# Experts' tiles in plain order with the empty ones last, passed by short products of TensorE, and output products two places behind

**Profiler page.** One profiled execution on the slowest core, in us unless ns is written; L12 is line 12 of the kernel. 1 busy time (PEld: TensorE's weight loads), 2 busy tenths in 40 slices (PEclk: granted clock), 3 DMA queues, 4 the chain that ended last, 5 costly groups with the idle time before them and its releaser, 6 DMA issues. The chain is left out here.

```text
span 1425.2 us, 33236 instructions
## 1 busy us (share of the span) xinstructions
PE 1260.9 (88%) x9024; PEld 611.2 (43%) x9024; DVE 1053.2 (74%) x1944; ACT 1127.8 (79%) x4586; POOL 335.5 (24%) x365
## 2 busy tenths in 40 slices
PE   5199999989999998999998999998789899885798
PEld 3133333334333334433333433333345555563575
DVE  6198888888888887888888888888664746573332
ACT  1299999999999999999999999999575756551221
POOL 3022222222222221222221222222013315042211
PEclk9599999999999999999999999999999999997899
DMA  6945543545444553435543355434240000322100
GB/s 144 184 79 78 79 74 59 78 66 77 63 72 72 78 72 60 74 63 78 81 74 60 59 80 78 63 59 74 77 171 8 0 7 29 132 108 71 43 27 13
DMA packets 71210, 102.05 MB, mean 72 GB/s; under 512 B 8604, under 2 KB 61473, under 8 KB 68832
## 3 DMA queue, kind: packets, MB, share of 16 engines
q1 hardware_dynamic: 69216, 96.33, 37.2%
q0 software_dynamic: 1920, 4.99, 1.3%
HBM read 44.66 MB, written 4.06 MB: 34 GB/s over the span
## 5 line engine op out<-in xcount | busy, mean ns | idle before, releaser
L320 ACT ACTIVATE pj<-ps,nmax 128x256 f32<-128x256 f32 x2048 | 932.9, 1084 | 53.4 <-DVE nmax L511 53.3
L320 ACT ACTIVATION_READ_ACCUMULATOR pj<-ps,nmax 128x1 f32 x2048 | 878.6, 819 | 0.0
L511 DVE TENSOR_REDUCE nmax<-ps 128x2 f32<-128x512 f32 x1024 | 688.0, 687 | 143.8 <-PE ps L354 136.2
L354 PE MATMUL ps<-q_stacked,ks 96*128 (+1 forms) x2048 | 403.0, 279 | 93.9 <-ACT pj L320 29.9
L354 PEld LDWEIGHTS ps<-q_stacked,ks 96*128 96x128 bf16 x2048 | 132.2, 97 | 486.3 <-ACT pj L320 356.4
L364 PE MATMUL po<-pj,vs 128*32 128x256 f32 x4096 | 324.0, 391 | 4.7 <-POOL vs L280 4.7
L280 POOL TENSOR_TENSOR vs<-pj,inv 128x256 f32<-128x256 f32 x128 | 79.3, 620 | 630.4 <-DVE inv L517 608.9
L338 PE MATMUL pp<-cT,wk 128*128 128x256 f32 x512 | 159.0, 395 | 10.2 <-DMA bv<-bv_dram 9.7
L343 PE MATMUL pp<-wv,cT 128*128 128x256 f32 x512 | 154.8, 385 | 0.0
L364 PEld LDWEIGHTS po<-pj,vs 128*32 128x32 f32 x4096 | 82.5, 108 | 110.4 <-issue 97.6
L728 POOL TENSOR_TENSOR spr<-spr,sinv 128x512 f32<-128x512 f32 x64 | 66.5, 1039 | 184.4 <-DVE sinv L986 184.4
(11 more groups left out here) (152 smaller groups left out, 1004.1 us busy)
## 6 DMA issues: line engine op xcount, KB each, us to landing
ks<-kp SPq DMA_DIRECT2D x384, 128.0 KB, 4.6
cT<-ctxT_dram SPq DMA_DIRECT2D x32, 512.0 KB, 3.4
fc<-fc_dram SPq DMA_DIRECT2D x8, 1024.0 KB, 12.7
pj<-pj_dram SPq DMA_DIRECT2D x2, 2048.0 KB, 8.2
q_stacked<-qp SPq DMA_DIRECT2D x12, 256.0 KB, 14.1
pj<-wqkv_dram SPq DMA_DIRECT2D x1, 3072.0 KB, 31.5
pj<-pj_dram SPq DMA_DIRECT2D x1, 3072.0 KB, 10.0
x<-x_dram SPq DMA_DIRECT2D x1, 1024.0 KB, 5.8
```

The source lines that it names most:

```text
L320: last = nc.scalar.activation(pr[:, par, h, :], ps[:, (2 * g + half) % SRING, i, :], ACT.Exp, bias=nmax[:, par, h:h + 1], accum_out=total[ ...
L354: mm = nc.tensor.matmul(ps[:, local % SRING, i, :], ks[:, parity, h, P * (jt % JC):P * (jt % JC + 1)], sb["q"][:, h, bass.ds(q0, T)], star ...
L511: nc.vector.tensor_reduce(nmax[:, jt % 2, 2 * hp:2 * hp + 2], ps[:, local % SRING, :, :], AX.X, ALU.max, negate=True).then_inc(max_ready, 1)
```

**Old kernel.**

| | us |
|---|---|
| median of 3 runs (lowest to highest) | 1429.57 (1428.87 to 1429.67) |
| the profiled execution's own time | 1427.05 |
| its span in the trace | 1425.2 |
| TensorE (PE) busy | 1260.9 (88%) |
| ScalarE (ACT) busy | 1127.8 (79%) |
| VectorE (DVE) busy | 1053.2 (74%) |

**Reference program.**

```python
def _L0_ffn_ref(x, router_w, expert_fc, expert_proj):
    B, T, D, E = (4, 256, 256, 8)
    HD = 4 * D
    logits = jnp.einsum('btd,ed->bte', x, router_w)
    probs = jax.nn.softmax(logits, axis=-1)
    expert_ids = jnp.argmax(probs, axis=-1)
    mask = jax.nn.one_hot(expert_ids, E, dtype=x.dtype)
    h = jnp.einsum('btd,edh->ebth', x, expert_fc)
    h = jnp.square(jax.nn.relu(h))
    out_e = jnp.einsum('ebth,edh->ebtd', h, expert_proj)
    output = jnp.einsum('ebtd,bte->btd', out_e, mask)
    return output
...
x = x + _L0_xattn_ref(_layernorm(x, axis=-1), ctx_1024, ctx_1024, ...)
x = x + _L0_attn_ref(_layernorm(x, axis=-1), ...)
x = x + _L0_ffn_ref(_layernorm(x, axis=-1), ...)
```

**Patch.** The order is made plain, so the empty tiles stand at places 12, 13 and 14. For an empty tile, TensorE now skips `turn_hidden` too, and each skipped group is stood for by one small product of constants into an unused part of PSUM, which raises the group's semaphore in the order of TensorE's queue. The waits move inside the branch for filled tiles, and each group loads its expert number anew. The loop of TensorE and VectorE is written with `output` and its sum two places behind, at the top of a place, where they were one place behind at its end. ScalarE's relu of the first half moves ahead of two copies, and a few waits of an engine on its own earlier work are added.

```diff
@@ -1163,18 +1163,20 @@
                 nc.scalar.activation(rl[:, half, :], bank[:, HID + half, :], ACT.Relu).then_inc(h_relu, 1)
 
             def copy_low(i):
+                act.wait_ge(ht_low, i)
                 act.wait_ge(ht_ready, 2 * i + 1)
                 nc.scalar.copy(hT[:, 0:HT // 2, :], bank[:, HTB, :].rearrange("p (a t) -> p a t", t=P))\
                     .then_inc(ht_low, 1)
 
             copy_rows(0)
             for i in range(SLOT_TILES + 1):
+                if i < SLOT_TILES:
+                    relu(i, 0)
                 if i > 0:
                     copy_low(i - 1)
                 if i < LAST:
                     copy_rows(i + 1)
                 if i < SLOT_TILES:
-                    relu(i, 0)
                     relu(i, 1)
 
         @block.tensor
@@ -1243,63 +1245,68 @@
             def hidden(i, c, e):
                 if c == 0:
                     pe.wait_ge(xt_copied, i + 1)
-                if i > 0:
-                    pe.wait_ge(h_relu, 2 * (i - 1) + c + 1)
                 with pe.If(e < E):
+                    if i > 0:
+                        pe.wait_ge(h_relu, 2 * (i - 1) + c + 1)
                     for k in range(KT):
                         mm = nc.tensor.matmul(bank[:, HID + c, :], xsT[:, i % 2, k, :],
                                               fc[:, bass.ds(nc.s_assert_le(e, E - 1), 1), k, 512 * c:512 * (c + 1)],
                                               start=(k == 0), stop=(k == KT - 1))
                     mm.then_inc(h_ready, 1)
                 with pe.If(e > E - 1):
-                    if i > 0:
-                        pe.wait_ge(h_relu, 2 * i + c)
-                    pe.sem_inc(h_ready, 1)
-
-            def turn_hidden(i):
+                    pass_by().then_inc(h_ready, 1)
+
+            def pass_by():
+
+                return nc.tensor.matmul(bank[:, LGB, 0:E], ones[:, :], ones[:, 0:E], start=True, stop=True,
+                                        skip_group_check=True)
+
+            def turn_hidden(i, e):
                 for c in range(2):
-                    pe.wait_ge(h_square, 2 * i + c + 1)
-                    if i > 0:
-                        pe.wait_ge(ht_high if c else ht_low, i)
-                    for a in range(4):
-                        mm = nc.tensor.transpose(bank[:, HTB + c, P * a:P * (a + 1)],
-                                                 hs[:, P * (4 * c + a):P * (4 * c + a + 1)], ident[:, :])
-                    mm.then_inc(ht_ready, 1)
-
-            def output(i):
-                e = pe.value_load(expert_int[0:1, i:i + 1], min_val=0, max_val=E)
-                pe.wait_ge(ht_low, i + 1)
-                pe.wait_ge(ht_high, i + 1)
-                if i >= 2:
-                    pe.wait_ge(y_summed, i - 1)
+                    with pe.If(e < E):
+                        pe.wait_ge(h_square, 2 * i + c + 1)
+                        if i > 0:
+                            pe.wait_ge(ht_high if c else ht_low, i)
+                        for a in range(4):
+                            mm = nc.tensor.transpose(bank[:, HTB + c, P * a:P * (a + 1)],
+                                                     hs[:, P * (4 * c + a):P * (4 * c + a + 1)], ident[:, :])
+                        mm.then_inc(ht_ready, 1)
+                    with pe.If(e > E - 1):
+                        pass_by().then_inc(ht_ready, 1)
+
+            def output(i, e):
                 with pe.If(e < E):
+                    pe.wait_ge(ht_low, i + 1)
+                    pe.wait_ge(ht_high, i + 1)
+                    if i >= 2:
+                        pe.wait_ge(y_summed, i - 1)
                     for a in range(HT):
                         mm = nc.tensor.matmul(bank[:, YB + i % 2, 0:D], hT[:, a, :],
                                               pj[:, bass.ds(nc.s_assert_le(e, E - 1), 1), a, :],
                                               start=(a == 0), stop=(a == HT - 1))
                     mm.then_inc(y_ready, 1)
                 with pe.If(e > E - 1):
-                    if i > 0:
-                        pe.wait_ge(y_summed, i)
-                    pe.sem_inc(y_ready, 1)
+                    pass_by().then_inc(y_ready, 1)
 
             turn_rows(0)
             pe.wait_ge(expert_ready, 1)
             pe.wait_ge(sb["fc_in"], 16 * E)
-            for i in range(SLOT_TILES + 1):
+            def expert_of(i):
+                return pe.value_load(expert_int[0:1, i:i + 1], min_val=0, max_val=E)
+
+            for i in range(SLOT_TILES + 2):
+                if i == 2:
+                    pe.wait_ge(sb["pj_in"], 16 * 4)
+                if i >= 2:
+                    output(i - 2, expert_of(i - 2))
                 if i < SLOT_TILES:
-                    e = pe.value_load(expert_int[0:1, i:i + 1], min_val=0, max_val=E)
-                    hidden(i, 0, e)
-                if i > 0:
-                    turn_hidden(i - 1)
+                    hidden(i, 0, expert_of(i))
+                if 1 <= i <= SLOT_TILES:
+                    turn_hidden(i - 1, expert_of(i - 1))
                 if i < LAST:
                     turn_rows(i + 1)
                 if i < SLOT_TILES:
-                    hidden(i, 1, e)
-                if i == 1:
-                    pe.wait_ge(sb["pj_in"], 16 * 4)
-                if i > 0:
-                    output(i - 1)
+                    hidden(i, 1, expert_of(i))
 
         @block.vector
         def _(dve):
@@ -1380,6 +1387,7 @@
                 .then_inc(target_ready, 1)
 
             def square(i, half):
+                dve.wait_ge(h_square, 2 * i + half)
                 dve.wait_ge(h_relu, 2 * i + half + 1)
                 if i > 0:
                     dve.wait_ge(ht_ready, 2 * (i - 1) + half + 1)
@@ -1387,6 +1395,7 @@
                     .then_inc(h_square, 1)
 
             def copy_high(i):
+                dve.wait_ge(ht_high, i)
                 dve.wait_ge(ht_ready, 2 * i + 2)
                 nc.vector.tensor_copy(hT[:, HT // 2:HT, :], bank[:, HTB + 1, :].rearrange("p (a t) -> p a t", t=P))\
                     .then_inc(ht_high, 1)
@@ -1398,14 +1407,14 @@
                 nc.vector.tensor_tensor(y[:, i % Y_RING, :], bank[:, YB + i % 2, 0:D], xs[:, i % XS_RING, D:2 * D],
                                         ALU.add).then_inc(y_summed, 1)
 
-            for i in range(SLOT_TILES + 1):
-                if i > 0:
+            for i in range(SLOT_TILES + 2):
+                if i >= 2:
+                    add_rows(i - 2)
+                if 1 <= i <= SLOT_TILES:
                     copy_high(i - 1)
                 if i < SLOT_TILES:
                     square(i, 0)
                     square(i, 1)
-                if i > 0:
-                    add_rows(i - 1)
 
 
 def program(nc, dram):
@@ -1438,7 +1447,7 @@
 def constants(np):
 
 
-    order = np.array([0, 1] + list(range(SLOT_TILES - 1, 1, -1)), np.float32)
+    order = np.arange(SLOT_TILES, dtype=np.float32)
     told = np.zeros((P, TT, 3), np.float32)
     told[:, :, 0] = np.arange(P)[:, None]
     told[:, :, 1] = P * np.arange(TT)
```

**Estimate beforehand.** TensorE was taken to bound the kernel where the change acts. Tail costs of 15.9 us against 21.0 gained 5.1 us; less 1.5 us for filled tiles, 3.6 us gained: 1426.0 us, range 1418 to 1437.

**Outcome.** New time over old: 0.9967, so close to no change.

| | us |
|---|---|
| before, median of 7 runs (lowest to highest) | 1429.57 (1427.50 to 1430.91) |
| after, median of 7 runs (lowest to highest) | 1425.50 (1424.05 to 1425.67) |
| ratio, 95% interval | 0.9967 (0.9957 to 0.9977) |
| profiled execution after: own time, span | 1425.58, 1423.8 |

The median fell by 4.07 us, which is a quotient of 0.9972; the ratio of 0.9967 is a separate estimate from the runs and stands for 4.7 us. Its interval allows a gain of 3.3 to 6.1 us (0.0023 and 0.0043 of 1429.57). The forecast was 1426.0 us, 3.57 us under the time before.

A forecast was written before the change was run, and what follows sets the result against it.

The forecast's parts named there:

- For filled tiles the order of TensorE's groups does not change: TensorE's queue: output two places behind at the top was claimed the same sequence as one behind at the end.
- 21.0 us go to empty tiles, slow restarts and the tail: First hidden product to last sum, before: 21.0 of 118.9 us left beside twelve filled tiles and the slow opening product.
- Passing eleven groups behind the last filled output costs 12.4 us: Tail of empty tiles: TensorE's sequencer passes eleven groups, 1.0 to 1.5 us each where uncovered, estimated 12.4 us.
- The last filled tile loses 3.5 us: Last filled tile, now before the empty ones: loses the products that covered its issuing, a cost of 3.5 us.
- The added number loads cost a filled tile 0.13 us, 1.5 us in all: Each filled tile: two more number loads and four more branches, mostly hidden behind queued products; 0.13 us, 1.5 in all.
- The feared case, 0.9 us a tile: Filled tiles: queue too short to cover added loads and branches, 9.9 us over eleven tiles, time 1434; slower overall given 0.35.

**Why the prediction was right in its outcome, and where its terms were off.**

The forecast was a gain of 3.6 us, to 1426.0 us; measured were 4.07 us, 1425.5.

**The main cause.** The experts' empty tiles cost less at the end than in the middle, and it is the order that puts them there: the plain order alone, in the old code, brought the kernel to 1425.76 us, where the whole change gave 1425.50. With the three empty tiles left out altogether, the expert stage (first hidden product to last sum) took 99.45 us in the old code and 101.26 us in the new; with them it took 118.94 and 113.46. So they cost 19.5 us before and 12.2 us after, a gain of 7.3, of which the filled tiles give back 1.8: 5.5 us.

**Why the order did it.** Before, TensorE was busy for 15.77 of 24 us around the empty tiles, at a mean granted clock of 0.72, and three groups of filled tiles ran slow there: 5.40 us for 3.45, 3.77 for 1.72 and 1.34 for 0.87, some 4.5 us. After, the clock was 1.00 from 1312 to 1413 us, and it fell only in the tail, where no long product was left to slow. The Trainium skill states on its page "TensorE: Matmul & The Clock Gate", section "Part 1: The HAM clock gate (the "warmup" mystery)", that the throttled state is the default and activity releases it. The traces agree: 0.72 around the pauses, 1.00 in the unbroken stretch. The plain order alone shortened the stage by 3.84 us. One slow group was left in it, the last filled `output` with 5.23 us for 3.45, so 1.8 us were lost in place of 4.5, and these 2.7 us are most of the 3.84 (an estimate from these rows).

**What the new passes add.** A new pass is one small product in place of a skipped group. With the empty tiles left in the middle these shortened the stage by 2.36 us, to 116.58. With the order already plain, a gain of theirs for three empty tiles is not shown. Behind the last filled `output` the old passes took 12.2 us and the new 10.7, so 1.5 us are saved; but ahead of it the filled tiles became dearer, by 1.8 us where no tile is empty. The stage with the whole change was still 1.64 us shorter than with the order alone (113.46 against 115.10), but 1.51 of that is the one slow `output` (5.23 us; with the whole change it took 3.72). With the old passes and twelve empty tiles, the same code up to there ran that `output` in 3.71 us behind the same pause, so the lower clock there is a matter of the execution, not of the old passes.

**"For filled tiles the order of TensorE's groups does not change."** Right. Writing `output` two places behind at the top of a place is the old sequence; the new trace has the same groups in the same order, and three of nine neighbouring tiles still stand 7.98 us apart.

**"21.0 us go to empty tiles, slow restarts and the tail."** Near. Leaving the empty tiles out took 19.5 us away, and 1.6 us of start and tail were left beside twelve tiles of 7.98 us and the slow opening product.

**"Passing eleven groups behind the last filled output costs 12.4 us."** Miscounted and mis-sized. The trace has thirteen passes there, not eleven. Yet the last filled `output` ended at 1408.17 and the last sum began at 1418.84: 10.7 us. A group with a number load ahead of it takes 1.0 to 1.2 us (1.04 from 1411.12 to 1412.16), but the second half of `turn_hidden`, which shares the load, takes 0.41 (1408.41 to 1408.82), and the first pass was covered by that output. The 12.4 us put some 1.1 on every group, as where a load is part of it.

**"The last filled tile loses 3.5 us."** Mis-sized: 3.3 us pass between the last two outputs (1401.13 to 1404.45), but 1.3 of them are transposes (of `turn_hidden` and `turn_rows`), which the 7.98 us a tile already held. 2.0 us are lost.

**"The added number loads cost a filled tile 0.13 us, 1.5 us in all."** Near. With no empty tiles in either kernel, tiles stood 8.09 us apart on average instead of 7.98, and the stage was 1.8 us longer. That is the net of all edits to the filled tiles; no run adds the loads alone. The feared case, 0.9 us a tile, did not come: each tile got two more number loads, and passes with and without one differ by 0.63 us, so of an estimated 1.3 us of added loads 0.11 showed. That products still running covered the rest fits the trace, where TensorE was busy for 88.84 of 89.00 us from 1312 to 1401. On the queue, the Trainium skill, "Advanced Engine Details and Errata", section "Engine Queue Depths", gives TensorE 64 places; no run here measured its depth.

**What the total hides, and luck.** The two over-sized costs, 1.7 and 1.5 us, left the forecast too low for the stage, which gained 5.5 us and not 3.6. (Part of the other 1.3 us is the opening, which took 8.33 us up to the first transposes of `turn_hidden` instead of 7.71, and the 0.3 us more that the filled tiles lost.) The median moved by 4.07 only, so that the forecast came within 0.5 us of it is partly luck; the interval of the gain, 3.3 to 6.1 us, holds both figures. In the profiled executions the stage began 4.2 us later after the change, at unchanged code. That is scatter as far as the record shows: over all eight traces the start lay between 1300.4 and 1307.1 us, on average at 1304.9 in the four with the old code and at 1304.6 in the four with the new. What makes it scatter stays open. The two kernels with twelve empty tiles at the end part the passes where the total of three could not: 1484.23 us with the old, 1472.12 with the new, 6.25 and 4.94 us a tile. In that long row the granted clock was 0.50, and the transposes of the old passes took 1.94 us in place of 0.87, so 1.3 us a tile is not the saving for three tiles; there it is the 1.5 us in all named above, about what the filled tiles lose.

**What to carry to other kernels.**

Empty work that can be known only at run time belongs at the end, or wherever no long product follows: what it costs in the middle is not the branches alone, but pauses that can lower TensorE's clock for the real work behind them. Price a pass by what the sequencer does, load by load, count which passes share a load, and set against a cheaper pass what it adds to the work that is not empty. When the parts ahead of a stage scatter by more than the gain, compare the stage itself in the traces, row by row, as one slow product can make the whole difference, and multiply the disputed cost (here, twelve empty tiles for three) until the total shows it.

**What was not expected of the hardware.**

- A number load on TensorE's sequencer is dear beside the product that it guards: in the changed kernel's tail two small products with branches but no load between them stood 0.41 us apart, with a load 1.04 us, so some 0.63 us for the load and what comes with it. A taken branch around an `output` (L1275) took 0.20 us in the chain of waits of the kernel before:

```profile
1326.95 0.20 PEldq L1275
```

  The Trainium skill, "Advanced Engine Details and Errata", section "Control Flow Timing", puts a compare-and-branch at about 0.108 us. The measurement decides here: 0.20 for this one.
- The passes hardly slowed with the clock. In the changed kernel's tail the two passes of `turn_hidden` stood 0.41 us apart at the granted clock of 1.00 (1408.41 to 1408.82) and 0.42 us at 0.51 (1417.05 to 1417.47). In the kernel with the new passes and twelve empty tiles, neighbouring tiles stood 4.94 us apart while the granted clock was 0.50:

```profile
1415.00:1462.00 47.00, 14.09 (x66) 7.55 (x66) 22.36 (x39) 20.55 (x38) 13.17 (x14) 0.50 0.10 26
```

  Most of the time there is "issue", between products of 0.17 to 0.20 us.
- With the order alone, the last filled `output` took 5.23 us instead of 3.72, after a pause of 2.3 us in which TensorE waited for ScalarE's relu: the granted clock was 0.58 from 1404 to 1408 us. Even a short wait ahead of a long product can meet the lower clock, but need not. In the six kernels with empty tiles, the first `output` behind such a pause, of 1.9 to 2.3 us, took 5.23 to 5.40 us three times (before the change, with the order alone, with the new passes alone) and 3.71 to 3.72 us three times (with the whole change, and in both kernels with twelve empty tiles). So some of the 5.48 us that the stage gained may be the luck of one execution.
